# Two pairs of narrow steps share one burst of value sums in a causal attention layer

## The chip, the cores and the metric

One core of one Trainium2 chip runs the whole layer. The metric is the device time of one execution in microseconds (us), the median over the runs.

## The reference

A transformer layer on x of 8 sequences of 1024 tokens of 256 features: attention, add and normalise, a feed-forward part, add and normalise. The change lies in the attention, whose core is this (16 heads of 16 features, the scores causal, the probabilities scaled by a gate for each key):

```python
scores = jnp.einsum('bhqd,bhkd->bhqk', q, k) * scale
scores = jnp.where(causal[None, None], scores, -jnp.inf)
probs = jax.nn.softmax(scores / TEMP, axis=-1)
probs = probs * gate
out = jnp.einsum('bhqk,bhkd->bhqd', probs, v)
return (out @ w_out.T + b_out) * 0.1
```

The feed-forward part quantises its operands to four bits in blocks of 16; the change doesn't touch it.

## The kernel before, in words

Three stages follow one another: `project` makes queries, keys and gated values; `attention` runs 32 groups, each of one sequence and four heads; `feed_forward` does the rest.

**A group** has 12 steps (`STEPS`, from `steps_of_group`). A step is one tile of 128 keys against the queries that may see it, in one half of the queries (512 of them). In half 0 the steps 0 to 3 have 512, 384, 256 and 128 queries; in half 1 the steps 4 to 8 have 512, and 9, 10 and 11 have 384, 256 and 128. A step is cut into units (`UNITS`, 20 in a group): two units of two heads for 512 and 384 queries, one unit of four heads for 256 and 128. So step 1 is units 2 and 3, step 2 unit 4, step 3 unit 5, step 4 units 6 and 7, step 9 units 16 and 17, step 10 unit 18 and step 11 unit 19.

**TensorE** does, for each unit in order: one piece of the maxima (below), the scores of the unit (L763, with L766 adding the mask of a diagonal tile) into one of two slots `st`, then the rest of the unit's pieces, and then, where the unit ends a set of steps, the sums of values of the set before (`sums_of`, L782). ScalarE takes the exponential of a unit from `st` into `pt` (L835), a ring of four steps. The sums multiply `pt` with the values `vg` into one bank `oo`. One step's sums are four f32 matmuls, one for each head, each on 32 of the 128 columns of the array; the trace shows each as two matmuls, thus eight in a burst. All other matmuls of the attention use the full width of the array.

**The maxima.** The softmax needs the largest score of each query ahead of the scores. So TensorE also computes the scores of a later group in the other orientation, in 38 pieces (numbered 0 to 37; `PIECES`, L735) of up to 512 columns, into a ring of three banks `mx`. VectorE reads each piece, adds the mask and takes the row maximum (L934: a custom instruction, then one that reads its accumulator). `piece` waits on `piece_max` until VectorE is through with the piece that had its bank, which is the third piece before (around the turn of the maxima, pieces 6 to 8, it differs). The table `BESIDE` says how many pieces go with each unit; one of them is ahead of the unit's scores, the others behind. Unit 18 has pieces 16 to 18, unit 19 has 19 to 21, unit 0 has 22 and 23, unit 1 has 24, unit 2 has 25 and 26, unit 3 has 27, unit 4 has 28 to 30, unit 5 has 31 and 32, unit 6 has 33, unit 7 has 34, unit 8 has 35 and 36. In the last two groups the pieces run out.

**Seven groups with weights.** In groups 2, 6, ... 26 VectorE, ScalarE and GpSimd also quantise a seventh of the weights (L958 to L976, L841, L889).

**Who waits for a set of sums** (`pv_done`, one count for each set): ScalarE before it overwrites a step of the ring `pt` (in `exponentials`), ScalarE's copy of the finished `oo` (`take`, after the exponentials of unit 7 for half 0, and of unit 1 of the next group for half 1), SyncE before it loads new queries and keys, and GpSimd before it spreads new values (these two once in a group).

The lines that set the order:

```python
SETS = [(s,) for s in range(NSTEP)]
# in the loop over the units on TensorE:
for e in es[:1]:
    piece(to, e)
scores(G, u)
for e in es[1:]:
    piece(to, e)
if u + 1 == UNITS_TO[s] and s == SETS[SET_OF[s]][-1]:
    if SET_OF[s]:
        sums_of(G, SETS[SET_OF[s] - 1])
    elif G:
        sums_of(G - 1, SETS[-1])
```

Of the kernel before, what the change touches and what calls it, by code (L numbers as in the profile page):

```python
# [18 lines left out]
QUAD = 512  # L19
# [35 lines left out]
def steps_of_group():  # L55

    out = []
    for qc in range(2):
        for kt in range(TT * (qc + 1)):
            first = max(QUAD * qc, P * kt)  # L60
            out.append((qc, kt, first, QUAD * (qc + 1) - first))
    return out


def units_of_group():

    out = []
    for s, (_, _, _, w) in enumerate(STEPS):
        out += [(s, (0, 1)), (s, (2, 3))] if 2 * w > QUAD else [(s, (0, 1, 2, 3))]
    return out  # L70
# [19 lines left out]
STEPS = steps_of_group()  # L90
NSTEP = len(STEPS)

SETS = [(s,) for s in range(NSTEP)]
NSET = len(SETS)
SET_OF = [next(i for i, t in enumerate(SETS) if s in t) for s in range(NSTEP)]
UNITS = units_of_group()
# [432 lines left out]
def attention(nc, env):  # L529
# [6 lines left out]
    with ExitStack() as c:  # L536
# [97 lines left out]
        with nc.Block() as block:  # L634
# [86 lines left out]
            def _(pe):  # L721
# [17 lines left out]
                def turn_maxima(G):  # L739

                    pe.wait_ge(parts_ready, G + 1)
                    if G + 1 < NGROUP:
                        pe.wait_ge(piece_max, (G + 1) * NOPS + OPS_TO[TURN_AT - BANKS + 1])
                    pe.matmul(MX[TURN_AT % BANKS][0:MROWS * GH * KT, 0:P], mparts[:].rearrange("p r c -> p (r c)"),
                              identb[:], start=True, stop=True).then_inc(mT_ps, 1)
# [23 lines left out]
                def sums_of(G, steps):  # L769
                    g = G % NG  # L770
                    if steps[0] == 0:
                        pe.wait_ge(v_spread, G + 1)
                    pe.wait_ge(exp_done, G * NUNIT + UNITS_TO[steps[-1]])
                    for s in steps:
                        qc, kt, q0, w = STEPS[s]
                        if kt == 0 and G + qc:

                            pe.wait_ge(o_ready, 2 * G + qc)
                        at = q0 - QUAD * qc
                        last = kt == TT * (qc + 1) - 1  # L780
                        for j in range(GH):
                            mm = pe.matmul(OO[32 * j:32 * j + 32, at:at + w], vg[:, G % VRING, kt, 32 * j:32 * j + 32],  # L782
                                           pt[:, s % RING, j, 0:w], start=(kt == 0), stop=last)
                    mm.then_inc(pv_done, 1)
# [7 lines left out]
                for G in range(NGROUP):  # L792
                    for u, (s, _) in enumerate(UNITS):
# [6 lines left out]
                        if G + 1 < NGROUP and u == NUNIT - EARLY + TURN_SLOT - 1:  # L800
                            turn_maxima(G + 1)
# [5 lines that stand above are left out]
                sums_of(NGROUP - 1, SETS[-1])  # L807

# [788 lines left out]
```

## Time and profile before

| | |
|---|---|
| three runs | 1886.39, 1891.16, 1895.64 us; median 1891.16 |
| profiled execution, its own time | 1889.43 us |
| its span in the trace | 1887.7 us |
| TensorE busy | 94% of the span |
| VectorE busy | 79% |
| ScalarE busy | 51% |
| GpSimd busy | 33% |

The engines work beside each other, so the shares don't add up to 100%. The ends of matmuls are modelled, their starts are recorded, so the costs on TensorE are best read from start to start. A stretch from the first scores of one group to those of the next is a period: 597.98 to 626.70 us is group 11, one without weights work, and 265.57 to 1153.36 us are groups 0 to 30. The attention runs from about 265 us to 1201 us.

### The profile page before, as it was taken

The page shows a single profiled execution, that of the slowest core. Times are in us where ns is not written, and L with a number is a line of the kernel's source. Part 1 is how long each engine was busy: PE and PEld are TensorE (multiplying, and loading weights), DVE is VectorE, ACT ScalarE, POOL GpSimd, SP SyncE. Part 2 cuts the span into 40 slices and gives each one's busy share as a digit, 9 for nine tenths or more (in the row PEclk, how much of TensorE's full clock was granted, in tenths as well). Part 3 has the DMA queues.
Part 4 walks back from the last instruction along what each step waited for, and adds up shares of the span by engine and source line. Part 5 has one row for each costly group of instructions (what it writes and reads, how often), then busy time and mean ns, then how long its engine had stood idle before and what let it go on. Part 6 is the DMA issues. An engine that isn't in the chain of part 4 may idle for free. (4 is left out here: it accounts for less than half of the span.)

```text
span 1887.7 us, 31194 instructions
## 1 busy us (share of the span) xinstructions
PE 1767.8 (94%) x10436; PEld 927.8 (49%) x10436; DVE 1487.6 (79%) x4723; ACT 953.8 (51%) x1300; POOL 624.6 (33%) x737
## 2 busy tenths in 40 slices
PE   6999879999999999999999999759999999999997
PEld 3555423443433434334343343336666666666665
DVE  5666478888888888888888886168888888888876
ACT  3554406666666666666666667523333333333331
POOL 5777610002011020110201101046555554555543
PEclk9999859999999999999999999889999999999998
DMA  5866663445465474563645631110000100010001
GB/s 156 232 203 202 179 132 50 70 71 100 72 95 88 66 111 68 87 94 62 112 70 82 102 54 44 43 45 12 23 23 30 37 22 22 22 39 27 11 12 34
DMA packets 141795, 141.76 MB, mean 75 GB/s; under 512 B 52705, under 2 KB 106081, under 8 KB 141665
## 3 DMA queue, kind: packets, MB, share of 16 engines
q1 hardware_dynamic: 141664, 140.12, 36.5%
q8 instruction: 70, 1.15, 0.3%
q14 instruction: 61, 0.49, 0.1%
HBM read 87.89 MB, written 42.99 MB: 69 GB/s over the span
## 5 line engine op out<-in xcount | busy, mean ns | idle before, releaser
L934 DVE CUSTOM_DVE_ANT_0 masked<-mx,future 128x512 bf16<-128x512 f32 (+3 forms) x1536 | 782.0, 554 | 127.8 <-PE mx L735 108.0
L835 ACT ACTIVATE pt<-st 128x1024 f32<-128x1024 f32 (+2 forms) x640 | 579.8, 942 | 335.1 <-PE st L766 268.5
L735 PE MATMUL mx<-kp,qp 96*128 96x512 bf16 (+3 forms) x1536 | 421.5, 338 | 23.5 <-DVE mneg L934 13.4
L763 PE MATMUL st<-qp,kp 99*128 99x512 bf16 (+3 forms) x1536 | 396.5, 328 | 6.1 <-ACT pt L835 4.7
L782 PE MATMUL oo<-pt,vg 128*32 128x512 f32 (+3 forms) x3072 | 328.2, 499 | 0.2 <-ACT pt L835 0.2
L735 PEld LDWEIGHTS mx<-kp,qp 96*128 96x128 bf16 x1536 | 133.0, 98 | 346.9 <-DVE mneg L934 231.1
L867 POOL CAST mparts<-mneg 128x32 bf16<-128x32 f32 x32 | 6.8, 212 | 594.7 <-DVE mneg L943 594.1
L766 PE MATMUL st<-identb,future 128*128 128x128 bf16 x1024 | 196.6, 220 | 0.0
L1255 PE MATMUL psum<-wdT,hT 128*128 128x256 f32 (+1 forms) x768 | 190.2, 390 | 0.0
L763 PEld LDWEIGHTS st<-qp,kp 99*128 99x128 bf16 x1536 | 145.0, 98 | 91.0 <-ACT pt L835 24.2
L1232 PE MATMUL psum<-wgT,xqT 128*128 128x352 f32 x512 | 165.9, 467 | 14.2 <-DVE h L1506 6.6
L1397 POOL TENSOR_TENSOR h<-h,hi 128x704 f32<-128x704 f32 x64 | 112.7, 1761 | 168.5 <-DVE hi L1451 128.9
L1255 PEld LDWEIGHTS psum<-wdT,hT 128*128 128x128 f32 (+1 forms) x768 | 141.3, 191 | 47.9 <-issue 21.6
L1232 PE MATMUL psum<-wuT,xqT 128*128 128x352 f32 x512 | 162.0, 459 | 0.0
L934 DVE DVE_READ_ACCUMULATOR2_ANT mneg<- 128x1 f32 x1536 | 127.7, 83 | 0.0
L1405 POOL TENSOR_TENSOR hq<-h,hs 128x704 f32<-128x704 f32 x64 | 90.0, 1406 | 107.6 <-DVE h L1456 107.6
L1232 PEld LDWEIGHTS psum<-wuT,xqT 128*128 128x128 f32 x512 | 97.5, 190 | 54.5 <-issue 0.5
L1317 ACT ACTIVATE sg<-psum 128x704 f32<-128x704 f32 x64 | 48.5, 757 | 149.0 <-PE psum L1232 149.0
L1232 PEld LDWEIGHTS psum<-wgT,xqT 128*128 128x128 f32 x512 | 92.8, 191 | 61.5 <-DVE h L1506 8.8
L514 PE MATMUL ps<-xnT,wqk 128*128 128x512 f32 x256 | 119.6, 612 | 1.0 <-ACT xnT L460 1.0
L766 PEld LDWEIGHTS st<-identb,future 128*128 128x128 bf16 x1024 | 101.1, 99 | 39.1 <-issue 1.1
L782 PEld LDWEIGHTS oo<-pt,vg 128*32 128x32 f32 x3072 | 61.4, 108 | 118.2 <-issue 103.4
(115 smaller groups left out, 1975.3 us busy)
## 6 DMA issues: line engine op xcount, KB each, us to landing
qk_parts<-parts SPq DMA_DIRECT2D x128, 192.0 KB, 2.9
qp<-qk_parts SPq DMA_DIRECT2D x192, 128.0 KB, 5.5
kp<-qk_parts SPq DMA_DIRECT2D x192, 128.0 KB, 7.6
attn<-in_x SPq DMA_DIRECT2D x16, 512.0 KB, 5.4
v_gated<-vp SPq DMA_DIRECT2D x16, 512.0 KB, 2.8
vraw<-v_gated SPq DMA_DIRECT2D x32, 256.0 KB, 4.8
attn<-oT SPq DMA_DIRECT2D x256, 32.0 KB
rs<-inverse_sums SPq DMA_DIRECT2D x32, 256.0 KB
```

The lines of the kernel that those rows point to most:

```text
L514: mm = pe.matmul(ps[QK_BANK + ft][:], wqk[:, k, ft * P:(ft + 1) * P], xnT[:, u, k], start=(k == 0), stop=(k == KH - 1))
L735: mm = pe.matmul(MX[bank_of(e)][:, at:at + w], qp[g][0:ROWS, j, qt * P:(qt + 1) * P], kp[g][0:ROWS, j, k0:k0 + w], start=True, stop=True)
L763: mm = pe.matmul(at, kp[g][0:ROWS + MROWS, j, kt * P:(kt + 1) * P], qp[g][0:ROWS + MROWS, j, q0:q0 + w], start=True, stop=not diag)
L766: mm = pe.matmul(at[:, 0:P], future[:, 2 * QUAD - P:], identb[:], start=False, stop=True)
L782: mm = pe.matmul(OO[32 * j:32 * j + 32, at:at + w], vg[:, G % VRING, kt, 32 * j:32 * j + 32], pt[:, s % RING, j, 0:w], start=(kt == 0), st ...
L835: act.activation(pt[:, s % RING, heads[0]:heads[-1] + 1, 0:w], unit(u), ACT.Exp, scale=EXP_SCALE).then_inc(exp_done, 1)
L934: dve.tensor_tensor_reduce(out=masked[:, bank_of(e), at:at + w], in0=MX[bank_of(e)][:, at:at + w], in1=mask, scale=-1.0, scalar=-MASKED, o ...
L1232: mm = pe.matmul(psum[:, bank + part, 0:HALF], xqT[:, k, t * P:(t + 1) * P], w[:, k, part * HALF:(part + 1) * HALF], start=(k == 0), stop= ...
L1255: mm = pe.matmul(psum[:, MIX + t % 2, 0:H], hT[0:rows, t % 2, k * P:(k + 1) * P], wdT[0:rows, k], start=(k == 0), stop=(k == IT - 1))
L1317: act.activation(sg[:, t % 2].rearrange("p (a c) -> p a c", a=2), psum[:, GATE:GATE + 2, 0:HALF], ACT.Silu).then_inc(silu_ready, 1)
L1397: pool.tensor_tensor(blocks(h[:, v]), blocks(h[:, v]), spread(hi[:, v], NB), ALU.mult).then_inc(hy_ready, 1)
L1405: pool.tensor_tensor(blocks(hq[:, half, t, 0:I]), blocks(h[:, v]), spread(hs[:, v], NB), ALU.mult).then_inc(hq_ready, 1)
```

## The change

Steps 2 and 3 form one set, and so do steps 10 and 11; the eight other steps stay sets of their own. `NSET` falls from 12 to 10.

```diff
-SETS = [(s,) for s in range(NSTEP)]
+NARROW = [(s, s + 1) for s in range(NSTEP - 1) if STEPS[s][3] + STEPS[s + 1][3] < QUAD]
+SETS = sorted([(s,) for s in range(NSTEP) if not any(s in t for t in NARROW)] + NARROW)
 NSET = len(SETS)
```

By the loop above the sums go to other places. They were: step 1 after unit 4, step 2 after unit 5, step 3 after unit 7; step 9 after unit 18, step 10 after unit 19, step 11 after unit 1 of the next group. They become: step 1 after unit 5, steps 2 and 3 in one burst after unit 7; step 9 after unit 19, steps 10 and 11 in one burst after unit 1 of the next group. The other sums stay where they were, and so do all scores and pieces. A joint burst waits once for the exponentials of its last step and counts `pv_done` once, at its end.

## Rows read from the trace of the kernel before

**Rows 1.** The page: busy time of each engine over the span.

```profile
span 1887.7 us, 31194 instructions
PE 1767.8 (94%) x10436; PEld 927.8 (49%) x10436; DVE 1487.6 (79%) x4723; ACT 953.8 (51%) x1300; POOL 624.6 (33%) x737
```

**Rows 2.** Stretch, length; busy PE, PEld, DVE, ACT, POOL; granted clock; DMA share; GB/s.

```profile
597.98:626.70 28.72, 28.64 (x226) 11.73 (x225) 24.69 (x98) 18.91 (x23) 1.68 (x6) 1.00 0.50 76
265.57:1153.36 887.79, 868.12 (x6742) 353.18 (x6743) 764.93 (x2956) 572.71 (x696) 100.81 (x220) 0.99 0.50 81
```

**Rows 3.** Groups of instructions, and waits of VectorE, 597.98 to 626.70 us.

```profile
L934 DVE CUSTOM_DVE_ANT_0 masked<-mx,future 128x512 bf16<-128x512 f32 (+3 forms) x49 | 25.0, 553 | 4.0 <-PE mx L735 3.7
L735 PE MATMUL mx<-kp,qp 96*128 96x512 bf16 (+3 forms) x49 | 13.1, 329 | 0.1
L782 PE MATMUL oo<-pt,vg 128*32 128x512 f32 (+3 forms) x96 | 10.2, 498 | 0.0
DVE masked L934 <- PE mx L735: 3.7, 9, 0.6
```

**Rows 4.** TensorE in order of time, units 18 to 2: start, length.

```profile
623.37 0.60 PE L735 MATMUL mx<-kp,qp 96*128 96x512 bf16 x2
623.59 0.38 PE L735 MATMUL mx<-kp,qp 96*128 96x512 bf16 x1
623.89 0.85 PE L782 MATMUL oo<-pt,vg 128*32 128x384 f32 x8
624.68 0.39 PE L735 MATMUL mx<-kp,qp 96*128 96x512 bf16 x1
625.38 0.60 PE L735 MATMUL mx<-kp,qp 96*128 96x256 bf16 x4
625.60 0.38 PE L735 MATMUL mx<-kp,qp 96*128 96x256 bf16 x2
625.90 0.64 PE L782 MATMUL oo<-pt,vg 128*32 128x256 f32 x8
626.14 0.40 PE L782 MATMUL oo<-pt,vg 128*32 128x256 f32 x4
626.48 0.39 PE L735 MATMUL mx<-kp,qp 96*128 96x512 bf16 x1
628.19 0.22 PE L766 MATMUL st<-identb,future 128*128 128x128 bf16 x1
628.34 0.42 PE L782 MATMUL oo<-pt,vg 128*32 128x128 f32 x8
628.70 0.39 PE L735 MATMUL mx<-kp,qp 96*128 96x512 bf16 x1
```

**Rows 5.** VectorE in order of time, the same stretch: pieces 17 and 18.

```profile
623.79 0.69 DVE L934 CUSTOM_DVE_ANT_0 masked<-mx,future 128x512 bf16<-128x512 f32 x1 [0.20 <-PE mx L735]
624.40 0.08 DVE L934 DVE_READ_ACCUMULATOR2_ANT mneg<- 128x1 f32 x1
...
625.01 0.08 DVE L934 DVE_READ_ACCUMULATOR2_ANT mneg<- 128x1 f32 x1
```

**Rows 6.** TensorE, then VectorE, units 4 to 6.

```profile
604.84 0.34 PE L735 MATMUL mx<-kp,qp 96*128 96x384 bf16 x1
605.48 0.33 PE L735 MATMUL mx<-kp,qp 96*128 96x384 bf16 x1
603.67 0.08 DVE L934 DVE_READ_ACCUMULATOR2_ANT mneg<- 128x1 f32 x1
604.57 0.08 DVE L934 DVE_READ_ACCUMULATOR2_ANT mneg<- 128x1 f32 x1
```

**Rows 7.** A group with weights, unit 3: VectorE, then pieces 26 and 27.

```profile
570.66 0.08 DVE L934 DVE_READ_ACCUMULATOR2_ANT mneg<- 128x1 f32 x1
570.30 0.90 PE L735 MATMUL mx<-kp,qp 96*128 96x128 bf16 x5
570.80 0.39 PE L735 MATMUL mx<-kp,qp 96*128 96x512 bf16 x1
```

## The prediction

> **What bounds the kernel now.** I read the page first, then the busy time by stretch, then one group in order of time on TensorE and VectorE. The page gives TensorE 94% and VectorE 79% of the span [rows 1]. By stretch it is sharper: in a group without weights work TensorE is busy 28.64 of 28.72 us, at the full granted clock (1.00, thus the 2.4 GHz level), while VectorE has 24.69 us of work [rows 2]. So TensorE sets the pace of the attention: time taken off it comes out of the total, as long as nothing else makes it wait. Over a whole group VectorE has 4.0 us to spare, nearly all of it waiting for TensorE's pieces, in 9 waits of at most 0.6 us [rows 3]. But the work comes in a fixed order and the ring `mx` holds three pieces. So what counts is the slack at the places from which the sums are moved.
>
> **The cost of a burst.** I measure from the start of the last matmul ahead of it to the start of the first behind it, less the time of that matmul's own columns. 512 columns take 0.22 us (623.37 to 623.59). For 384 queries: 624.68 - 623.59 - 0.21 = 0.88 us. For 256: 626.48 - 625.60 - 0.21 (two pieces of 256) = 0.67 us. For 128: 628.70 - 628.19 - 0.05 = 0.46 us [rows 4]. The columns themselves are four passes: 0.64, 0.43 and 0.21 us. What is left is 0.24 us each time, whatever the width: a fixed price of going into the burst and out of it. It holds one turn from the first four matmuls to the second four, which have other weights: 626.14 - 625.90 = 0.24 us for 0.21 us of columns, so 0.03 us a turn [rows 4].
>
> **What the change takes away.** Two bursts of 256 and 128 cost 0.67 + 0.46 = 1.13 us. The joint one has one fixed price (0.24), the same columns (0.64) and two more turns (0.05): 0.93 us. This saves 0.19 us, 64 times: 12 us if nothing else moves. The turn between two steps is not in this trace. It is bounded by 0.03 us from below (the turn inside a burst, also with new weights) and by the whole 0.24 us from above, or a little more if weight loads came into the open as well. Nothing lets it be less than nothing. I take 0.03 us, the nearest row, since the eight matmuls behind the turn are of the same kind and have the same mode of the array.
>
> **What it moves, second half.** The sums of step 9 leave the place behind unit 18 for the one behind unit 19. They stood between piece 18 (623.59) and piece 19 (624.68), and gave VectorE 0.88 us to catch up. Without them, pieces 19, 20 and 21 come 0.88 us earlier: at 623.80, 624.50 and 624.72 [rows 4]. Each needs the bank of the third piece before it. VectorE is done with piece 17 at 624.40 + 0.08 and with piece 18 at 625.01 + 0.08, and these times don't move: VectorE still waits for TensorE ahead of piece 17 (0.20 us) and works through from there [rows 5]. From VectorE's end to TensorE's start, where TensorE waits for it, there are 0.06 us (570.66 + 0.08 to 570.80) [rows 7]. So piece 20 starts at 624.54, and piece 21 only at 625.15 instead of 624.72: TensorE stands idle for 0.43 us in all. That is new: in the group read above TensorE waited for next to nothing ahead of its pieces and bursts (0.1 and 0.0 us) [rows 3]. Behind piece 21 the sums of step 9 run (0.88) where step 10's did (0.67), so piece 22 comes 625.15 - 625.60 + 0.21 = 0.24 us earlier than before; behind unit 1 the joint burst costs 0.93 us for 0.46, so piece 25 comes 0.43 - 0.19 = **0.24 us later** than before. VectorE, by then, is ahead and waits for TensorE again, so this stays.
>
> **First half.** The sums of step 1 go from behind unit 4 to behind unit 5. Piece 31 would start at 604.84 - 0.88 = 603.96; the bank of piece 28 is free at 603.67 + 0.08 + 0.06 = 603.81: no wait. Piece 32 would start at 604.60; the bank of piece 29 is free at 604.57 + 0.14 = 604.71: a wait of 0.11 us [rows 6]. Piece 33 follows step 1's sums and has time. At unit 8 the net is 0.19 - 0.11 = **0.08 us earlier**.
>
> **Groups with weights.** There VectorE has more to do, and piece 27 already waits for it [rows 7], by 0.29 us: the four matmuls of piece 26 start at 570.30 and have 4 x 0.05 us of columns, so piece 27 could have started at 570.51 instead of 570.80. The 0.24 us of the second half fall into this wait, so I put these seven places at nothing.
>
> **Costed at nothing.** The waits of the joint burst for the exponentials: it stands where step 3's or 11's sums stood, and the scores ahead of it already waited for the same unit. The ring `pt`: the step that overwrites step 2 comes three steps behind the joint burst. ScalarE's copy of `oo` after unit 1: it stands behind the exponentials of that unit, which end some 0.1 to 0.2 us after the joint burst does; if this cover went, ScalarE would be late by as much, and it is busy 18.91 of 28.72 us [rows 2]. SyncE's next load of queries and keys and GpSimd's spreading of values are let go some 0.3 us later, in a period of 28.72 us, and are needed about a group later. No DMA is added or moved on its queue.
>
> **The sum.** Pieces run beside the second half in 30 groups: 23 times +0.24, 7 times 0: +5.5 us. Beside the first half in 31: -0.08 each: -2.5 us. Three joint bursts have no pieces beside them and give their full 0.19: -0.6 us. In all **+2.4 us** (0.13%). On the profiled execution's own 1889.43 us that makes 1891.8; the median of the three runs is 1.7 us above that execution. I predict 1893 us.
>
> **Rivals.** (1) *TensorE alone decides*: VectorE keeps up and the 12 us come out, 1891 - 12 = 1879 us. For it speaks that TensorE is 99.7% busy in the group and that VectorE has 4.0 us to spare [rows 2, 3]. Against it speaks the slack at pieces 21 and 32, which is smaller than the 0.88 us moved. It would need VectorE's pieces 17 and 18 to be done 0.4 us sooner, and nothing does that. The Trainium skill ("TensorEngine Tiling (Array Packing)", Key Properties) says that changing the tiling mode drains TensorE; by that rule alone, with 64 changes in and out fewer, the time would fall as in this rival. The fixed 0.24 us agrees with it, the waits for banks are another matter.
>
> (2) *The turn between two steps costs as much as leaving and entering*: the second step's weights (and its other tile of `pt`) come in only when the first step's matmuls are through. Then the joint burst saves nothing, the losses stay, and the time is 1893 + 62 x 0.19 = 1905 us (+0.7%). It decides from about 0.14 us a turn: (9.5 - 2.4) / 62 = 0.11 us above my 0.03. For it: no row shows two steps one behind the other. Against it: the second four of a burst already have new weights, and start 0.03 us behind the first four's columns [rows 4]. The Trainium skill ("TensorE: Matmul & The Clock Gate", Part 3, The mechanism) says that a weight load overlaps matmuls in flight only when its row group differs, and all of these use all rows; by that rule this rival would hold. The turn inside the burst speaks against it.
>
> (3) *The change doesn't join what it says.* 256 + 128 is below 512 and 384 + 256 is not, so just (2,3) and (10,11) are joined. No chance is given to this.
>
> **How the numbers follow.** A measurement of this kernel tells about 0.5% (9.5 us) from no change. My forecast has 0.79, rival 1 has 0.08, rival 2 and its milder forms (a turn of 0.14 us and more, or a VectorE that falls further behind) 0.13. Within the forecast the turn may be anything up to 0.1 us (+4 us), the waits may be half as long or a half longer (-7 or +7 us, the whole of them being 23 x 0.43 + 31 x 0.11 = 13 us), and the runs before spread by 4.5 us about their median. This gives 1884 to 1902 us, which leaves out both rivals' own values.
>
> **What would show it.** Right: the period of a group without weights work goes from 28.72 to about 28.9 us; TensorE has a new wait of about 0.4 us for VectorE ahead of the second half of unit 19's pieces and one of 0.1 us in unit 5; the joint burst costs 0.93 us by the same measure; 64 bursts of 16 matmuls stand in the trace. Wrong: a turn far from 0.03 us, a period of 28.4 us (rival 1), or waits elsewhere, such as ScalarE's copies or the scores held up by the exponentials.

## The result, and the profile after

The changed kernel has a median of 1886.1 us over 19 runs (1879.73 to 1891.01), the kernel before 1890.49 us over 19 (1884.84 to 1895.72). The ratio is 0.9973, with a 95% interval of 0.9963 to 0.9983: faster by 5 us (3.2 to 7.0), where I had forecast 2.4 us more. The profiled execution of the changed kernel is its slowest of the 19 (1891.01 us). Its first group starts its scores 8 us later than that of the kernel before, ahead of anything that the change touches, so the two spans can't be set against each other. What the change does must be read from the groups.

The page of the changed kernel, and its busy time by stretch (the columns of [rows 2]): group 11, without weights work; group 10, with weights work; groups 1 to 30.

```profile
span 1889.2 us, 31194 instructions
PE 1759.1 (93%) x10436; PEld 940.4 (50%) x10436; DVE 1473.8 (78%) x4723; ACT 959.2 (51%) x1300; POOL 624.6 (33%) x737
```

```profile
602.99:631.65 28.66, 28.36 (x226) 12.10 (x225) 24.27 (x98) 19.13 (x23) 1.68 (x6) 1.00 0.52 76
572.87:602.99 30.12, 28.99 (x227) 12.12 (x226) 27.15 (x104) 19.81 (x24) 7.06 (x11) 1.00 0.59 90
311.71:1179.80 868.09, 851.24 (x6726) 360.49 (x6725) 739.82 (x2915) 578.17 (x697) 102.68 (x222) 1.00 0.50 81
```

The same view of the kernel before, for the two stretches that stand in no group above:

```profile
567.63:597.98 30.35, 29.17 (x226) 11.72 (x225) 27.56 (x104) 19.70 (x24) 6.75 (x10) 1.00 0.57 89
305.61:1177.61 872.00, 859.21 (x6726) 349.44 (x6724) 752.13 (x2915) 572.61 (x697) 103.31 (x222) 1.00 0.51 81
```

A period without weights work went from 28.72 [rows 2] to 28.66 us, one with weights work from 30.35 to 30.12, and groups 1 to 30 together from 872.00 to 868.09 us: 3.9 us less. Most groups of one kind agree within 0.02 us in their periods; a few without weights work stray (group 16 took 29.15 us before and 30.11 after, group 28 took 29.82 and 28.67), and no run explains these. In the short period TensorE is busy for 28.36 of 28.66 us, where it was busy for all but 0.08 us. So it now waits, as forecast, and still the period is shorter. Here are unit 18 to unit 1 of the changed kernel on TensorE; they answer to [rows 4].

```profile
628.54 0.81 PE L736 MATMUL mx<-kp,qp 96*128 96x512 bf16 x3
629.59 0.22 PE L767 MATMUL st<-identb,future 128*128 128x128 bf16 x1
629.71 0.39 PE L736 MATMUL mx<-kp,qp 96*128 96x256 bf16 x2
630.32 0.39 PE L736 MATMUL mx<-kp,qp 96*128 96x256 bf16 x2 [0.22 <-DVE mneg L935]
630.64 0.85 PE L783 MATMUL oo<-pt,vg 128*32 128x384 f32 x8
631.43 0.39 PE L736 MATMUL mx<-kp,qp 96*128 96x512 bf16 x1
...
633.29 0.86 PE L783 MATMUL oo<-pt,vg 128*32 128x256 f32 x16
```

VectorE in the same stretch, beside [rows 5]:

```profile
628.95 0.69 DVE L935 CUSTOM_DVE_ANT_0 masked<-mx,future 128x512 bf16<-128x512 f32 x1 [0.20 <-PE mx L736]
629.57 0.08 DVE L935 DVE_READ_ACCUMULATOR2_ANT mneg<- 128x1 f32 x1
...
630.18 0.08 DVE L935 DVE_READ_ACCUMULATOR2_ANT mneg<- 128x1 f32 x1
```

Pieces 17, 18 and 19 now follow one another (the group of three at 628.54). VectorE is through with piece 18 at 630.18 + 0.08, and piece 21 starts at 630.32, 0.06 us behind that. Piece 20 started at 629.71, so piece 21 could have followed at 629.93: a wait of 0.39 us. Piece 20 itself comes 0.12 us behind the start of the mask's matmul ahead of it, where the matmuls of 128 columns before that follow one another in 0.06: a wait of 0.06 us. The profile writes only 0.22 us beside piece 21, since the modelled end of the matmul ahead of it covers the rest. Such a wait must be read from start to start.

The first half, units 4 to 8, beside [rows 6]:

```profile
608.97 0.76 PE L736 MATMUL mx<-kp,qp 96*128 96x512 bf16 x3
610.14 0.34 PE L736 MATMUL mx<-kp,qp 96*128 96x384 bf16 x1
610.41 0.85 PE L783 MATMUL oo<-pt,vg 128*32 128x384 f32 x8
...
612.19 0.38 PE L764 MATMUL st<-qp,kp 99*128 99x512 bf16 x1
612.49 0.41 PE L783 MATMUL oo<-pt,vg 128*32 128x256 f32 x2
612.73 0.62 PE L783 MATMUL oo<-pt,vg 128*32 128x256 f32 x12
612.95 0.40 PE L783 MATMUL oo<-pt,vg 128*32 128x128 f32 x8
613.06 0.29 PE L783 MATMUL oo<-pt,vg 128*32 128x128 f32 x4
613.28 0.39 PE L736 MATMUL mx<-kp,qp 96*128 96x256 bf16 x2
```

The last five rows are one joint burst, cut at the starts of its fours (a four is one matmul for each head, the four side by side on the array), and the piece behind it. By the prediction's measure it costs 613.28 - 612.19 - 0.21 = 0.88 us. From four to four it takes 0.24, 0.22 and 0.11 us, for 0.21, 0.21 and 0.11 us of columns. So only the first turn costs 0.03 us; the one between the two steps and the one behind it cost next to nothing. All 64 joint bursts of the trace have these three times. The weight loads (PEld) beside these matmuls, of a burst of two fours before and of the joint one:

```profile
625.90 0.16 PEld L782 LDWEIGHTS oo<-pt,vg 128*32 128x32 f32 x8 [0.21 <-issue]
```

```profile
612.49 0.59 PEld L783 LDWEIGHTS oo<-pt,vg 128*32 128x32 f32 x16 [0.42 <-issue]
```

There is one load for each matmul. In the kernel before all eight are over at 626.06, ahead of the second four at 626.14 [rows 4], so its weights came in while the first four ran.

One question is left: with a saving of 2 x 0.24 us and waits of 0.55 us a group, the period should still have risen.

### The profile page after: what moved, and what is told of

Read it like the earlier page. It is cut to its first block and busy times, and to the rows that moved or that the text cites. A ratio compares the mean times of both kernels' runs of the same rounds, so it can differ in the third digit from the quotient of the medians.

```text
span 1889.2 us, 31194 instructions
## 1 busy us (share of the span) xinstructions
PE 1759.1 (93%) x10436; PEld 940.4 (50%) x10436; DVE 1473.8 (78%) x4723; ACT 959.2 (51%) x1300; POOL 624.6 (33%) x737
## 5 line engine op out<-in xcount | busy, mean ns | idle before, releaser
L935 DVE CUSTOM_DVE_ANT_0 masked<-mx,future 128x512 bf16<-128x512 f32 (+3 forms) x1536 | 770.0, 554 | 139.9 <-PE mx L736 118.5
L736 PE MATMUL mx<-kp,qp 96*128 96x512 bf16 (+3 forms) x1536 | 415.2, 338 | 30.3 <-DVE mneg L935 21.0
L783 PE MATMUL oo<-pt,vg 128*32 128x512 f32 (+3 forms) x3072 | 314.3, 496 | 0.4 <-ACT pt L836 0.4
L736 PEld LDWEIGHTS mx<-kp,qp 96*128 96x128 bf16 x1536 | 128.7, 97 | 353.8 <-DVE mneg L935 233.8
L783 PEld LDWEIGHTS oo<-pt,vg 128*32 128x32 f32 x3072 | 67.3, 108 | 101.7 <-issue 62.3
```

The source lines that it names most:

```text
L736: mm = pe.matmul(MX[bank_of(e)][:, at:at + w], qp[g][0:ROWS, j, qt * P:(qt + 1) * P], kp[g][0:ROWS, j, k0:k0 + w], start=True, stop=True)
L935: dve.tensor_tensor_reduce(out=masked[:, bank_of(e), at:at + w], in0=MX[bank_of(e)][:, at:at + w], in1=mask, scale=-1.0, scalar=-MASKED, o ...
```

## The experiments

Two theories stood at the start. **Theory A** takes the waits and savings above as they are and adds a third term, which the trace of before shows once one looks for it: small waits of TensorE for ScalarE around unit 8, 0.14 us in each group without weights work, which the first half's move does away with. **Theory B** says that each pair brings the same small gain. All periods below are those of groups without weights work, the medians of the trace, unless another group is named.

**One pair at a time.** Only steps 2 and 3, then only steps 10 and 11:

```diff
-NARROW = [... < QUAD]
+NARROW = [... < QUAD][:1]
```

> Only steps 2 and 3 are joined (steps 1, 9, 10, 11 of the second half stay as before). Theory A (the joint burst saves 0.24 us; moving the sums of step 1 costs a wait of 0.11 us at piece 32; the small waits of unit 8 for ScalarE, 0.14 us, go): period of a group without weights work 28.72 - 0.24 + 0.11 - 0.14 = 28.45 us, time 8 us below before (ratio 0.9957). Theory B (both pairs bring the same small gain, half of what the change brought): period 28.69, time 2.5 us below before (0.9987).

```diff
-NARROW = [... < QUAD]
+NARROW = [... < QUAD][1:]
```

> Only steps 10 and 11 are joined. Theory A (the joint burst saves 0.24 us, the sums of step 9 behind unit 19 cost a wait of 0.44 us at pieces 20 and 21): period 28.72 + 0.20 = 28.92 us, time 4 to 5 us above before (ratio 1.0024); the small waits of unit 8 for ScalarE stay as before. Theory B: period 28.69, time 2.5 us below before (0.9987).

Measured: the first pair alone 1884.42 us, ratio 0.9956 (0.9940 to 0.9971), period 28.45. The second alone 1893.5 us, ratio 0.9999 (0.9983 to 1.0015), period 28.94. Group 11 of each, by stretch:

```profile
599.16:627.61 28.45, 28.36 (x226) 11.99 (x225) 24.44 (x98) 18.91 (x23) 1.67 (x6) 1.00 0.44 77
```

```profile
597.91:626.86 28.95, 28.64 (x227) 11.82 (x226) 24.53 (x98) 19.12 (x23) 1.67 (x6) 1.00 0.47 76
```

Theory B falls: the first pair gives 0.27 us a group, the second takes 0.22. The time of the second came out lower than expected: the ratio's interval is -3.2 to +2.8 us, for 4 to 5 us more. Groups with weights work explain 0.5 us of it: their period fell from 30.35 to 30.27 us, since the wait of 0.29 us at piece 27 [rows 7] went altogether, for a loss of 0.22 us. That leaves about 4 us that the groups should have added, just outside the interval. Why the time rose less stays open; the sign of the second pair is read from its periods, not from its time.

**Moved, but not joined.** The twelve sets of before, each due behind a unit given by a table (20 and above: the next group):

```diff
+DUE = [3, 5, 6, 7, 9, 11, 13, 15, 17, 19, 20, 21]
...
-                        if u + 1 == UNITS_TO[s] and s == SETS[SET_OF[s]][-1]:
-                            if SET_OF[s]:
-                                sums_of(G, SETS[SET_OF[s] - 1])
-                            elif G:
-                                sums_of(G - 1, SETS[-1])
+                        for t, due in enumerate(DUE):
+                            if u == due:
+                                sums_of(G, (t,))
+                            elif u + NUNIT == due and G:
+                                sums_of(G - 1, (t,))
+                sums_of(NGROUP - 1, SETS[-2])
                 sums_of(NGROUP - 1, SETS[-1])
```

> The sums of steps 1, 2 and 3 stand behind units 5, 6 and 7, those of 9, 10 and 11 behind units 19, 0 and 1: moved as by the change, but each a burst of its own. Theory A: the waits without the savings, 0.44 + 0.11 us, less the 0.14 us at unit 8: period 29.13 us, time 9 to 10 us above before (ratio 1.005). Theory B (moving costs nothing): period and time as before (1.000).

Measured: 1900.08 us, ratio 1.0037 (1.0024 to 1.0051), period 29.15. So the move alone costs 0.43 us a group (0.45 + 0.11 us of waits for banks, less the small waits for ScalarE, which are gone here too), and joining, 29.15 to 28.67, gives 0.48 us, which is 0.24 us a joint burst: the whole fixed price.

**The small waits for ScalarE.** The kernel before on ScalarE, then on TensorE, units 6 to 9:

```profile
607.18 1.94 ACT L835 ACTIVATE pt<-st 128x1024 f32<-128x1024 f32 x2 [0.84 <-PE st L763]
609.00 0.60 ACT L817 ACTIVATE oT<-oo 128x512 f32<-128x512 f32 x1
```

```profile
607.97 0.39 PE L735 MATMUL mx<-kp,qp 96*128 96x256 bf16 x2
608.26 0.61 PE L763 MATMUL st<-qp,kp 99*128 99x512 bf16 x2
...
608.92 0.39 PE L735 MATMUL mx<-kp,qp 96*128 96x128 bf16 x4
609.17 0.61 PE L763 MATMUL st<-qp,kp 99*128 99x512 bf16 x2
609.40 0.38 PE L763 MATMUL st<-qp,kp 99*128 99x512 bf16 x1
609.75 0.64 PE L782 MATMUL oo<-pt,vg 128*32 128x512 f32 x4
```

ScalarE starts the exponentials of unit 6 at 607.18 and goes straight on with unit 7 and the copy of `oo`. TensorE's scores of unit 8 need the slot of unit 6, those of unit 9 the slot of unit 7, and the sums of step 4 need the copy. Each comes a little late. From start to start, less the columns, there are 608.26 - 607.97 - 0.21 = 0.08 us, 609.17 - 608.92 - 0.21 = 0.04 us and 609.75 - 609.40 - 0.21 = 0.14 us. None of these has a releaser in the profile: the modelled ends hide them. The changed kernel:

```profile
612.06 1.94 ACT L836 ACTIVATE pt<-st 128x1024 f32<-128x1024 f32 x2 [1.17 <-PE st L764]
613.89 0.60 ACT L818 ACTIVATE oT<-oo 128x512 f32<-128x512 f32 x1
```

```profile
613.28 0.39 PE L736 MATMUL mx<-kp,qp 96*128 96x256 bf16 x2
613.51 0.60 PE L764 MATMUL st<-qp,kp 99*128 99x512 bf16 x2
...
614.06 0.49 PE L736 MATMUL mx<-kp,qp 96*128 96x256 bf16 x5
614.39 0.38 PE L764 MATMUL st<-qp,kp 99*128 99x512 bf16 x1
614.61 0.38 PE L764 MATMUL st<-qp,kp 99*128 99x512 bf16 x1
614.91 0.64 PE L783 MATMUL oo<-pt,vg 128*32 128x512 f32 x4
```

At the same three places: 613.51 - 613.28 - 0.21 = 0.02 us, 614.39 - 614.06 - 0.32 = 0.01 us (one matmul of 256 columns and four of 128) and 614.91 - 614.61 - 0.21 = 0.09 us. So the waits were 0.06, 0.03 and 0.05 us, 0.14 us in all. ScalarE now starts unit 6 1.45 us ahead of the scores of unit 8 (613.51 - 612.06), where it was 1.08 us. To see whether this is what removes the waits, the next kernel does this one thing:

```diff
 # the kernel before with a table DUE as in the experiment above;
 # the line with - is the old order written as such a table
-DUE = [3, 4, 5, 7, 9, 11, 13, 15, 17, 18, 19, 21]
+DUE = [3, 4, 6, 7, 9, 11, 13, 15, 17, 18, 19, 21]
```

> The kernel before with one edit: the sums of step 2 stand behind unit 6 instead of unit 5, still a burst of their own; nothing is joined. Theory E (the small waits of TensorE for ScalarE at units 8 and 9 come from ScalarE starting late on unit 6, and go when the scores of unit 6 come 0.67 us earlier): these waits go, and the slack of pieces 33 and 34 (1.05 and 1.14 us) holds, so the period falls from 28.72 to 28.59 us and the time by some 3 to 4 us (ratio 0.998). Rival F (the waits went only because joint bursts are shorter): period and waits as before.

Measured: 1883.33 us against 1889.17 of before, ratio 0.9969 (0.9955 to 0.9982), period 28.57. Nothing is joined in it, and the move of one burst by one unit brings about as much as the whole change. Theory E stands and rival F falls. The period is 0.15 us shorter, where the rows above gave 0.14. In groups with weights work the same wait is larger. All waits of TensorE by line from 400 to 1100 us, in the kernel before and then in this one:

```profile
PE mx L735 <- DVE mneg L934: 3.2, 8, 1.2
PE st L763 <- ACT pt L835: 2.9, 6, 0.5
PE mx L744 <- DVE mneg L934: 1.6, 6, 0.3
```

```profile
PE mx L736 <- DVE mneg L936: 5.4, 14, 0.6
PE mx L745 <- DVE mneg L936: 1.6, 6, 0.3
```

The row for ScalarE (6 waits, up to 0.5 us) is gone. It is also gone in every other kernel here in which the scores of unit 6 come earlier, and stays in the two in which they don't. Hardly any of it is won there: TensorE's waits for VectorE at L735 (now L736) rise from 3.2 to 5.4 us, and the period of those groups is 30.31 instead of 30.35.

**Can the waits for banks be had back?** First the wide steps' sums in their old places, behind units 4 and 18:

```diff
-if u + 1 == UNITS_TO[s] and s == SETS[SET_OF[s]][-1]:
+if u + 1 == UNITS_TO[s] and s == SETS[SET_OF[s]][0]:
```

> Both pairs joined, but the sums of steps 1 and 9 stay behind units 4 and 18, where they were before the change. Theory A: first half without a wait, -0.24 - 0.14 us; second half: pieces 22 to 24 come 0.67 us earlier, as no burst stands behind unit 19, and piece 24, whose slack before was 0.22 us, waits 0.5 us in all: +0.27 us. Period 28.61 us, time 3 to 4 us below before (ratio 0.998). Rival C (the waits come only from moving the sums of steps 1 and 9): no waits at all, period 28.10, time 18 us below before (0.990).

Measured: 1883.69 us, ratio 0.9963 (0.9946 to 0.9980), period 28.62. TensorE at unit 1, then VectorE:

```profile
625.70 0.38 PE L736 MATMUL mx<-kp,qp 96*128 96x512 bf16 x1
626.37 0.39 PE L736 MATMUL mx<-kp,qp 96*128 96x512 bf16 x1 [0.29 <-DVE mneg L935]
```

```profile
626.23 0.08 DVE L935 DVE_READ_ACCUMULATOR2_ANT mneg<- 128x1 f32 x1
```

Piece 24 could have followed piece 23 at 625.92 and starts at 626.37, when piece 21's bank is free. The wait has gone from piece 21 to piece 24. Rival C (period 28.10) falls. The same with the first pair alone:

```diff
-NARROW = [... < QUAD]
+NARROW = [... < QUAD][:1]
-if u + 1 == UNITS_TO[s] and s == SETS[SET_OF[s]][-1]:
+if u + 1 == UNITS_TO[s] and s == SETS[SET_OF[s]][0]:
```

> Only steps 2 and 3 are joined, and the sums of step 1 stay behind unit 4; the second half is as before the change. Theory A: no new wait in the first half, -0.24 us for the joint burst and -0.14 us for the waits of unit 8 for ScalarE: period of a group without weights work 28.72 - 0.37 = 28.35 us, time some 10 us below before (ratio 0.9945). If the wait of 0.11 us at piece 32 were no loss of its own, the period would stay at the 28.45 us of the kernel with the first pair alone.

Measured: 1882.66 us, ratio 0.9939 (0.9918 to 0.9960), period 28.33. The 0.11 us at piece 32 was a loss of its own.

**The change, with the waiting pieces later:**

```diff
-BESIDE = [2, 1, 2, 1, 3, 2, 1, 1, 2, 1, 2, 2, 2, 2, 2, 2, 2, 2, 3, 3]
+BESIDE = [3, 1, 2, 1, 3, 1, 2, 1, 2, 1, 2, 2, 2, 2, 2, 2, 2, 2, 3, 2]
```

> The changed kernel with the two pieces that wait moved on by a unit: piece 32 to unit 6, piece 21 to unit 0. Theory A: the wait of 0.11 us in the first half goes. In the second half VectorE works without a pause from piece 17 to 24, so of the 0.39 us at piece 21 some 0.27 us come back at piece 24, whose slack is 0.18 us. Period 28.67 - 0.11 - 0.39 + 0.27 = 28.44 us, ratio to before 0.9935. Rival C (each wait is a matter of its own piece): period 28.17 us, ratio 0.990.

Measured: 1880.21 us, ratio 0.9931 (0.9915 to 0.9947), period 28.44: theory A's number. Pieces 22 to 24 and the scores behind them:

```profile
621.40 1.10 PE L736 MATMUL mx<-kp,qp 96*128 96x512 bf16 x3
622.34 0.38 PE L764 MATMUL st<-qp,kp 99*128 99x512 bf16 x1
```

Three pieces of 0.22 us take 0.94 us. So of the 0.39 us, 0.28 come back, at piece 24.

**Both pairs, steps 1 and 9 in place, pieces 23 and 24 later.** The line of the in-place kernel, and

```diff
-BESIDE = [2, 1, 2, 1, 3, 2, 1, 1, 2, 1, 2, 2, 2, 2, 2, 2, 2, 2, 3, 3]
+BESIDE = [1, 1, 3, 1, 3, 2, 1, 1, 2, 1, 2, 2, 2, 2, 2, 2, 2, 2, 3, 3]
```

> Both pairs joined, steps 1 and 9 in place, and two pieces come later: piece 23 goes from unit 0 to unit 1, piece 24 from unit 1 to unit 2, behind the joint burst. Theory A: the wait of 0.46 us at piece 24 goes, since VectorE gets the time of the burst, 0.05 us at piece 22 stay. Period 28.72 - 0.24 - 0.14 - 0.24 + 0.05 = 28.15 us, time some 16 us below before (ratio 0.9915). Rival D (VectorE has no time to give in this stretch, the wait only moves on to pieces 25 to 28): period 28.6 us, ratio 0.997.

Measured: 1877.67 us against 1892.13 of before, ratio 0.9909 (0.9890 to 0.9928), period 28.23, where 28.15 was expected. The wait at piece 24 is gone; the missing 0.07 us is a new wait at piece 27, which needs the bank of piece 24, and piece 24 now comes late. Group 11:

```profile
599.91:628.14 28.23, 28.14 (x227) 11.93 (x226) 24.47 (x98) 19.01 (x24) 1.67 (x6) 1.00 0.47 77
```

The same table on the kernel before:

> The kernel before (no sets joined) with the pieces of the third expectation alone: 23 in unit 1, 24 in unit 2. Theory A: nothing waited there, so the period stays at 28.72 us and the time within 0.1% of before. If the pieces were what pays in the kernel that has both, this would be faster by the same 0.4 us a group.

Measured: 1892.12 us, ratio 1.0002 (0.9990 to 1.0014), period 28.81: 0.09 us longer, for the same wait at piece 27. So the table pays nothing by itself; it makes room for the joint burst.

Last, piece 27 moved as well:

```diff
-BESIDE = [1, 1, 3, 1, 3, 2, ...]
+BESIDE = [1, 1, 3, 0, 4, 2, ...]
```

> The fastest kernel so far (both pairs joined, steps 1 and 9 in place, pieces 23 and 24 later) with piece 27 moved from unit 3 to the front of unit 4, behind the sums of step 0, which takes the wait of 0.07 us that it had. Period 28.23 - 0.07 = 28.16 us and 2 us less, ratio to before 0.990, if pieces 28 to 30, now one place later, find their banks free; if piece 30 waits instead, the period stays at 28.2 us or above.

Measured: 1872.62 us against 1888.62 of before in its own comparison, ratio 0.9916 (0.9903 to 0.9930), period 28.22: no shorter. The wait moved on again, to piece 33 (0.07 us). Groups with weights work did get shorter, 29.88 us where the version ahead of it has 30.16. The two last versions can't be told apart; by their ratios to the kernel before, both beat it and the changed one (0.9973).

## Why the prediction was wrong

- **What bounds the kernel**: right. TensorE sets the pace and VectorE's ring of three banks decides what a moved burst costs.
- **The waits for banks**: right in place and size. Piece 21: 0.43 us forecast for pieces 20 and 21 together, 0.45 measured (0.06 and 0.39). Piece 32: 0.11 forecast, 0.11 measured. The kernel that moves without joining shows them alone.
- **The saving of a joint burst**: mis-sized. I put it at 0.19 us (cost 0.93), with 0.03 us for each of the two further turns; they cost nothing, the joint burst costs 0.88, and it saves 0.24. That is 0.05 us in 57 places (in the seven others it falls into the wait at piece 27): 2.9 us. By itself this takes the forecast from +2.4 to -0.5 us.
- **"Costed at nothing", the step that failed.** I checked what the move would make late, not what it would make early, and the list left out the waits that TensorE already had for ScalarE. The sums of step 2 went away from in front of unit 6. Counted from unit 4 on, ScalarE got the scores of unit 6 0.56 us sooner (0.88 + 0.67 us of bursts taken away, 0.88 put back, 0.11 lost), while unit 8 came only some 0.2 us sooner, and 0.14 us of waits in units 8 and 9 went in each group without weights work: 3.2 us over 23 groups. I had called TensorE free of waits there, on the profile's word. The first half thus gives 0.24 - 0.11 + 0.14 = 0.27 us, not 0.08; the kernel with the first pair alone measured 0.27.
- **Groups with weights work**: forecast 0.08 us shorter (first half only), measured 0.23. The wait at piece 27 took in the second half's loss, as forecast, and gave back 0.08 us besides (second pair alone: 30.27 us), as it went whole: 0.29 us for a loss of 0.22; the rest is the first half, which gave 0.15 us there (first pair alone: 30.20).
- **The sum**: the terms give 0.45 - 0.24 - 0.27 = -0.06 us in a group without weights work. 22 of these make -1.3 us, the seven with weights work 7 x -0.23 = -1.6 us, and group 30, which has no pieces beside its second half, -0.6 us: -3.5 us, for -3.9 measured in groups 1 to 30. The other 0.4 us lies in the groups that stray. The time fell by 3.2 to 7.0 us, which agrees with it.
- **Rivals**: TensorE alone deciding (1879 us) did not happen, as forecast. Rival 2, by which the turn costs as much as leaving and entering, is refuted by the fours' starts. The Trainium skill ("TensorE: Matmul & The Clock Gate", Part 3, The mechanism) has, in its list of what overlaps, a weight load overlap matmuls in flight only where the row groups differ; ahead of that list the same section also lets a load into the background weight buffer go ahead. Here all rows are shared, and the eight loads are over 0.08 us before the second four starts (626.06 and 626.14), so the measurement decides against the narrower sentence.
- The time lay in the range given, but on the side of zero that I had not forecast.

## What to carry to other kernels

When work moves along a tuned order, follow both directions: who now waits longer, and who now gets its input sooner. Read waits from start to start against the columns of each matmul, not from the idle column: here the modelled ends hid 0.17 us of one wait of 0.39, and three waits of 0.03 to 0.06 us whole. And before joining bursts, ask what catches up while they run: the fixed price is saved once, but the other engine's time must be given back somewhere in its queue, by moving pieces as well.

## What the runs showed of the hardware

A burst of f32 matmuls on 32 columns each, standing among bf16 matmuls of full width, costs 0.24 us beyond its columns, the same for 128, 256 and 384 queries; whether the 32 columns or the other type cost this, no run separates; a second step joined to it adds its columns and nothing else. The first turn in a burst costs 0.03 us and the later ones next to nothing, with 16 weight loads recorded for the 16 matmuls. Why the first differs is not settled: nothing was tried on it.
